# Four homes for the input rows of state-only tiles, normalised in one batch, with the state products one block later

### Which function is being tuned?

```python
x = x + attn(layernorm(x))
x = x + ffn(layernorm(x))

def attn(x):                                   # 16 heads of 64
    mixed = x @ W_qkv.T                        # 3072 columns
    q, k, v = split(silu(causal_conv4(mixed)), 3)
    z, beta = x @ W_z.T, sigmoid(x @ W_b.T)
    g = -exp(A_log) * softplus(x @ W_a.T + dt_bias)
    q, k = l2norm(q) / 8, l2norm(k)
    # per head, over time:
    S = S * exp(g_t) + outer(k_t, v_t * beta_t)
    o_t = q_t @ S
    return (rmsnorm(o) * silu(z)) @ W_out.T

def ffn(x):                                    # complex product, W unfolded from two small factors
    return concat(xr @ Wr.T - xi @ Wi.T + br, xr @ Wi.T + xi @ Wr.T + bi)
```

### What does the change do?

In state-only tiles x and its normalised form get four homes each: s_xa0, s_xa1 and two of the four s_x2 buffers for x, s_lnx0, s_lnx1 and the two s_ln2 buffers for the normalised form (these are otherwise used by own tiles only). All four pieces of the next tile are measured by the end of the K blocks, their reciprocal deviations come in one batch on ScalarE instead of two, and the pieces are normalised early in the V blocks. The transposes of x go out behind V blocks 1 and 3 instead of 1 and 6, behind the v transpose of that block instead of ahead of it; each k transpose goes out in its own V block instead of two blocks ahead. The state products of block i come one block later, so that blocks 4 to 7 fall into the next tile. At the start, the loads of the first four pieces of x go ahead of the constants, and VectorE builds the factors of the feed-forward weights after the second K pair instead of ahead of the first. The diff, cut to its core:

```diff
+    def xhome(self, m):
+        return m % 4 if m // 4 <= self.npre else m % 2
+    def lnhome(self, m):
+        return m % 4 if 1 <= m // 4 <= self.npre else m % 2
...
-    bnA = sb("s_bnA", [128, 2, 16], F32)
+    bnA = sb("s_bnA", [128, 4, 16], F32)
...
+    xhomes = [xa[0], xa[1], x2[0], x2[1]]
+    lnhomes = [lnx[0], lnx[1], ln2[0], ln2[1]]
...
# tensor_program, K blocks of the next tile, then V blocks
             if u > 0 and late is None:
-                state(u - 1, 5)
+                state(u - 1, 4)
             conv(u, K_)
...
-                    state(u, i - 3)
+                    if i > 3:
+                        state(u, i - 4)
...
# scalar_program
-            if m < 4:
-                act.wait_ge(sem("v_stat"), 2 * m + 2)
-                rstd(bnA[:, m % 2:m % 2 + 1, :], "a_rstd", 2 * m)
-            else:
-                act.wait_ge(sem("v_stat"), 2 * m + 4)
-                rstd(bnA, "a_rstd", p.rstd1(m) - 2)
+            n = 1 if m < 4 else 4 if m // 4 <= NPRE else 2
+            act.wait_ge(sem("v_stat"), 2 * (m + n))
+            rstd(bnA[:, m % 4:m % 4 + n, :], "a_rstd", p.rstd1(m) - 2)
...
                 silu_v(u, 4)
-                ln1_rstd(m + 2)
                 silu_v(u, 5)
...
# vector_program
         ln1_norm(0)
+        ln1_norm(1)
         ln1_stats(2)
-        ln1_norm(1)
+        ln1_norm(2)
         ln1_stats(3)
-        ln1_norm(2)
         ln1_norm(3)
-        diag(2)
-        factors()
         diag(3)
...
             if u > 0 and not p.own(u - 1):
+                kscale(u - 1, 6)
                 kscale(u - 1, 7)
...
             halo_out(u, K_)
+            if u == 0:
+                factors()
...
-            elif u > 0:
+            kpair(4)
+            if u > 0 and late is None:
                 chain_tile(u - 1)
-            kpair(4)
...
             halo_out(u, K_ + 2)
+            if not p.own(u):
+                ln1_stats(m)
...
-            ln1_stats(m)
+            if p.own(u):
+                ln1_stats(m)
             ln1_stats(m + 1)
+            if not p.own(u):
+                ln1_stats(m + 2)
+                ln1_stats(m + 3)
...
                 kscale(u, 1)
+                ln1_norm(m + 2)
+                ln1_norm(m + 3)
                 halo_in(u, V_ + 4)
                 pre_copy(u, V_ + 4)
                 halo_out(u, V_ + 2)
-                ln1_stats(m + 2)
-                ln1_stats(m + 3)
...
                 kscale(u, 4)
-                ln1_norm(m + 2)
-                ln1_norm(m + 3)
                 kscale(u, 5)
-                kscale(u, 6)
...
# sync_program
         x_load(1)
+        x_load(2)
+        x_load(3)
         const("c_i128f", i128f, d_i128)
...
-        x_load(4)
-        x_load(5)
+        for m in range(4):
+            x_load(p.xnext(m))
         const("c_g1", fg1, d_g1)
...
-                k_turn(u - 1, 7)
                 v_turn(u - 1, 7)
...
-                k_turn(u, 0)
-                k_turn(u, 1)
                 for i in range(8):
+                    k_turn(u, i)
                     weights(u, V_ + i)
-                    if i == 1:
-                        x_turn(m)
-                        x_turn(m + 1)
                     if i >= 1:
                         v_turn(u, i - 1)
-                    if i < 5:
-                        k_turn(u, i + 2)
-                    if i == 6:
-                        x_turn(m + 2)
-                        x_turn(m + 3)
+                    if i in (1, 3):
+                        x_turn(m + i - 1)
+                        x_turn(m + i)
```

More of the change, by code:

```diff
@@ L174, in silu, with xprev, xnext, lnprev @@
         return self.dpos[(u, cc)] + 1
+    def xhome(self, m):
+        return m % 4 if m // 4 <= self.npre else m % 2
+    def lnhome(self, m):
+        return m % 4 if 1 <= m // 4 <= self.npre else m % 2
+    def xprev(self, m):
+        return [i for i in range(m) if self.xhome(i) == self.xhome(m)]
+    def xnext(self, m):
+        return next((i for i in range(m + 1, 4 * self.nt) if self.xhome(i) == self.xhome(m)), 4 * self.nt)
+    def lnprev(self, m):
+        return [i for i in range(m) if self.lnhome(i) == self.lnhome(m)]
     def xsem(self, m):
-        return (f"x{m}", 16) if m in (2, 3) else (f"x{m % 2}", 16 if m < 2 else 16 * (m // 2))
+        return (f"x{self.xhome(m)}", 16 * len(self.xprev(m)) + 16)
     def turned(self, m):
-        return ("a_first", m + 1) if m < 4 else (f"xturn{m % 2}", 16 * (m // 2 - 1))
+        if m < 4:
+            return ("a_first", m + 1)
+        return (f"xturn{self.lnhome(m)}", 16 * len([i for i in self.lnprev(m) if i >= 4]) + 16)
     def rstd1(self, m):
-        return 2 * m + 2 if m < 4 else 8 + 2 * (m // 2 - 1)
+        t = m // 4
+        if t == 0:
+            return 2 * m + 2
+        if t <= self.npre:
+            return 8 + 2 * t
+        return 8 + 2 * self.npre + 4 * (t - self.npre - 1) + 2 * (m % 4 // 2 + 1)
 def build_program():
@@ L300, in xrow @@
         return d_x[m * 128:(m + 1) * 128, :]
-    def xbuf(m):
-        return x2[m - 2] if m in (2, 3) else xa[m % 2]
+    xhomes = [xa[0], xa[1], x2[0], x2[1]]
+    lnhomes = [lnx[0], lnx[1], ln2[0], ln2[1]]
     def chunk(c):
@@ L578, in tensor_program @@
             elif u > 0:
-                state(u - 1, 6)
+                state(u - 1, 5)
             proj(u, K_ + 3)
@@ L586, in tensor_program @@
             elif u > 0:
-                state(u - 1, 7)
+                state(u - 1, 6)
             proj(u, K_ + 4)
@@ L595, in tensor_program @@
                 attend(late, 6)
+            elif u > 0:
+                state(u - 1, 7)
             proj(u, K_ + 5)
@@ L898, in scalar_program @@
         ln1_rstd(1)
+        first_copy(0)
+        first_copy(1)
         ln1_rstd(2)
-        first_copy(0)
         ln1_rstd(3)
-        first_copy(1)
         first_copy(2)
@@ L1015, in ln1_stats @@
                 return
-            bn = bnA[:, m % 2, :]
+            bn = bnA[:, m % 4, :]
             dve.wait_ge(sem(p.xsem(m)[0]), p.xsem(m)[1])
[L1018 to L1021, removed]
+            if m >= 4:
+                dve.wait_ge(sem("v_norm"), m - 3)
+            dve.bn_stats(out=bn[:, 0:6], in_=xhomes[p.xhome(m)][:, 0:512])
+            dve.bn_stats(out=bn[:, 6:12], in_=xhomes[p.xhome(m)][:, 512:1024]).then_inc(sem("v_stat"), 1)
             dve.wait_ge(sem("v_stat"), 2 * m + 1)
@@ L1027, in ln1_norm @@
                 return
-            bn = bnA[:, m % 2, :]
+            bn = bnA[:, m % 4, :]
             dve.wait_ge(sem("a_rstd"), p.rstd1(m))
-            if m >= 2:
-                dve.wait_ge(sem(p.turned(m - 2)[0]), p.turned(m - 2)[1])
-            dve.tensor_scalar(out=lnx[m % 2], in0=xbuf(m), scalar1=bn[:, 12:13],
+            if p.lnprev(m):
+                before = p.turned(p.lnprev(m)[-1])
+                dve.wait_ge(sem(before[0]), before[1])
+            dve.tensor_scalar(out=lnhomes[p.lnhome(m)], in0=xhomes[p.xhome(m)], scalar1=bn[:, 12:13],
                               scalar2=bn[:, 15:16], op0=ALU.subtract,
@@ L1298, in ln2_norm @@
                 dve.wait_ge(sem(f"x2turn{n % 2}"), 16 * (n // 2))
+            elif NPRE:
+                last = p.turned(4 * NPRE + 2 + n)
+                dve.wait_ge(sem(last[0]), last[1])
             dve.tensor_scalar(out=ln2[n % 2], in0=x2[c], scalar1=bn[:, 12:13],
@@ L1717, in x_load @@
                 return
-            if m >= 4:
-                sp.wait_ge(sem("v_norm"), (m - 4 if m in (4, 5) else m - 2) + 1)
-            sp.dma_start(out=xbuf(m), in_=xrow(m)).then_inc(sem(p.xsem(m)[0]), 16)
+            if p.xprev(m):
+                sp.wait_ge(sem("v_norm"), p.xprev(m)[-1] + 1)
+            sp.dma_start(out=xhomes[p.xhome(m)], in_=xrow(m)).then_inc(sem(p.xsem(m)[0]), 16)
         def weights(u, cc):
@@ L1750, in x_turn @@
             sp.dma_start_transpose(out=lnxT[u % 2][:, :, chunk(c)],
-                                   in_=lnx[m % 2]).then_inc(sem(f"xturn{m % 2}"), 16)
-            x_load(m + 2)
+                                   in_=lnhomes[p.lnhome(m)]).then_inc(sem(p.turned(m)[0]), 16)
+            x_load(p.xnext(m))
         def k_turn(u, i):
@@ L1776, in xr_load @@
             elif c < 2:
-                sp.wait_ge(sem("v_norm"), c + 3)
+                sp.wait_ge(sem("v_norm"), 4 * NPRE + c + 3)
             else:
@@ L1794, in sync_program @@
         x_load(1)
+        x_load(2)
+        x_load(3)
         const("c_i128f", i128f, d_i128)
         const("c_cw", cw.rearrange("p a b -> p (a b)"), d_cw)
-        x_load(2)
         const("c_prow", prow[:, 0:2], d_prow)
-        x_load(3)
         const("c_sel", sel, d_sel)
```

### What did one profiled run look like?

How to read it: one execution, slowest core, us unless ns; L and a number is a source line. 1 busy time by engine, 2 the same in 40 slices (tenths; PEclk the granted TensorE clock), 3 DMA queues, 4 the chain that set the end, 5 groups by cost and what they waited for, 6 DMA issues and landing times.

```text
span 835.4 us, 16682 instructions; the slowest of 8 cores (794.0 to 835.4 us)
## 1 busy us (share of the span) xinstructions
PE 678.2 (81%) x4562; PEld 307.5 (37%) x4562; DVE 408.2 (49%) x871; ACT 374.9 (45%) x586; POOL 119.6 (14%) x198
## 2 busy tenths in 40 slices
PE   0499698698789779469988979987897998997666
PEld 0244243243234234124434434443443443443222
DVE  4346424424424414225457545567654455765375
ACT  1256355345346336145565666255345715554110
POOL 2210000000000001003333320133022012220100
PEclk9899989889989979789999989999999999999779
DMA  6978957745655767997998837246563826156013
GB/s 154 230 140 162 209 120 172 145 128 143 160 140 142 160 152 132 180 196 147 182 217 197 180 100 213 71 109 144 131 168 92 215 70 111 46 127 191 13 26 126
DMA packets 157425, 119.87 MB, mean 143 GB/s; under 512 B 120076, under 2 KB 121374, under 8 KB 157328
## 3 DMA queue, kind: packets, MB, share of 16 engines
q1 hardware_dynamic: 146384, 103.19, 50.4%
q0 software_dynamic: 10944, 15.53, 12.5%
HBM read 87.51 MB, written 15.32 MB: 123 GB/s over the span
## 4 chain that ended last, share of the span: by engine, by line
PE 62%; DMA 11%; issue 8%; DVE 7%; SPq 6%; ACT 4%; DVEq 1%; ACTq 0%; POOLq 0%
PE pRG L376 30%; PE pRG L390 11%; DMA s_vt<-s_v 5%; PE pRG L556 5%; PE pRG L523 5%; DMA s_lnxT<-s_lnx 3%; SPq L1750 2%; PE pO L474 1%; PE pG L418 1%; DVE s_Sx L1235 1%; PE pA L439 1%; DMA s_rr<-gsel 1%; PE pO L489 1%; SPq L1759 1%; PE pG L402 1%
## 5 line engine op out<-in xcount | busy, mean ns | idle before, releaser
L376 PE MATMUL pRG<-s_lnxT,s_w 128*128 128x512 bf16 x1408 | 351.0, 396 | 3.4 <-ACT s_v L792 2.8
L376 PEld LDWEIGHTS pRG<-s_lnxT,s_w 128*128 128x128 bf16 x1408 | 134.5, 101 | 165.6 <-issue 29.6
L390 PE MATMUL pRG<-s_pre,s_diag 128*128 128x512 bf16 x608 | 159.9, 386 | 23.7 <-DVE s_pre L1091 19.1
L1091 DVE CAST s_pre<-pRG 128x512 bf16<-128x512 f32 x76 | 52.5, 691 | 195.2 <-PE pRG L376 194.6
L390 PEld LDWEIGHTS pRG<-s_pre,s_diag 128*128 128x128 bf16 x608 | 56.7, 99 | 91.9 <-issue 36.8
L770 ACT CAST s_pre<-pRG 128x512 bf16<-128x512 f32 x76 | 44.5, 586 | 74.9 <-PE pRG L376 74.9
L792 ACT ACTIVATE s_v<-pRG 128x512 bf16<-128x512 f32 x64 | 37.7, 597 | 60.6 <-DMA s_vt<-s_v 31.7
L780 ACT ACTIVATE s_k<-pRG 128x512 bf16<-128x512 f32 x64 | 38.2, 597 | 37.7 <-PE pRG L390 36.9
L1200 DVE TENSOR_TENSOR s_kt<-s_kt,s_ekT 128x512 bf16<-128x512 bf16 x64 | 45.3, 741 | 13.7 <-DMA s_kt<-s_k 13.1
L523 PE MATMUL pRG<-s_wout,s_og 128*128 128x512 bf16 x192 | 48.5, 411 | 4.0 <-DVE s_og L1273 4.0
L556 PE MATMUL pRG<-s_wbig,s_ln2T 128*128 128x512 bf16 x192 | 46.3, 398 | 6.3 <-DVE s_x L1285 3.7
(11 more groups left out here) (130 smaller groups left out, 747.3 us busy)
## 6 DMA issues: line engine op xcount, KB each, us to landing
s_w<-wscr SPq DMA_DIRECT2D x144, 256.0 KB, 3.0
s_xa<-x SPq DMA_DIRECT2D x30, 512.0 KB, 5.6
s_w<-wcat POOLq DMA_DIRECT2D x32, 256.0 KB, 6.0
wscr<-s_w SPq DMA_DIRECT2D x32, 256.0 KB, 5.1
s_x<-x SPq DMA_DIRECT2D x14, 512.0 KB, 5.1
y<-s_x SPq DMA_DIRECT2D x12, 512.0 KB, 3.1
s_eb<-escr POOLq DMA_DIRECT2D x12, 256.0 KB, 5.0
s_wout<-woutd POOLq DMA_DIRECT2D x8, 256.0 KB, 6.9
```

The source lines that it names most:

```text
L376: ins = pe.matmul(ps, wr[i % NW][:, chunk(dc)], lnxT[u % 2][:, dc, :], start=(dc == 0), stop=(dc == 7))
L390: ins = pe.matmul(ps, dg[:, cc, chunk(tap)], pre[:, i % NB, tap:tap + 512], start=(tap == 0), stop=(tap == 3))
L1091: dve.tensor_copy(out=pre[:, i % NB, 3:515], in_=pR[p.bank[(u, cc)]]).then_inc(sem("v_pre"), 1)
```

### How fast was the old version?

| | us |
|---|---|
| time, median of 3 runs (range) | 839.13 (838.81 to 839.25) |
| the profiled execution's own time | 837.15 |
| its span on the slowest core (core 5) | 835.4 |
| spans of the even cores 0, 2, 4, 6 | 794.2, 794.2, 794.0, 796.6 |
| spans of the odd cores 1, 3, 5, 7 | 829.5, 835.0, 835.4, 833.1 |
| TensorE busy on core 5 | 678.2 (81%) |
| core 5, 180 to 250 us: TensorE busy; granted clock | 58.27 of 70.00; 0.93 |
| core 5, 25 to 110 us: DMA share; GB/s | 0.88; 183 |
| core 5, the wait for the first copy to s_pre (L1091) ahead of the first convolution | 7.5 |
| core 6, the same wait | 7.8 |

### Did it help?

The edit saved 1.7% of the run time.

The changed kernel takes 826.01 us (median of 4 runs, 822.45 to 826.65) beside 839.19 us for the kernel before in the same job: a ratio of 0.9834, 95% interval 0.9806 to 0.9863. It is 13 us faster; 44 us were forecast. In some later executions one die ran at a lower granted clock and several per cent longer; medians and ratios leave those out, and of the run with the states put back only the two undisturbed executions, 833.11 and 833.86 us, are used.

A forecast was written before the change was run, and what follows sets the result against it. Odd cores set the end; winning 40, some 8 and 4 us, about 52, brings them to 783 us. Then the even cores bound it: 796.6 less 4, and 3 between span and timed run, gives 795 us, range 780 to 814.

The forecast's parts named there:

- the one on the transposed v: Odd cores' state-only tiles, TensorE's wait for transposed v before the state products: a third of the 32.2 us stays.
- 40 of 60.4 us: Odd cores' state-only tiles: 40 us won of TensorE's waits for transposed v (32.2 us) and next x (28.2 us).
- the later states: State-only tiles: the state products move one block, about 3 us, later, leaving the v transposes more time.
- The premise: State-only tile: the 4.76 us hole arises because v's transpose stands behind two x transposes on the sync queue.
- the count: V blocks of a state-only tile: twenty transposes of 1.2 us each queue in about eight blocks of 3 us.
- this tile gains less: State-only tiles 0 and 4, the first and fifth: they gain less than the others; no separate size given.
- The wait for the next x: End of the odd cores' state-only tiles, before the gates: nearly all of the 28.2 us wait should go.
- The even cores: They gain only at the start, factors no longer ahead of the first copy: 4 of 7.8 us wait counted.
- The way to slower that was feared: VectorE waits for later K transposes ahead of copies freeing TensorE: 3 us in five tiles, 854 us; slower 0.03.
- 4 of 7.5 us: Start of the odd cores: 4 us of the 7.5 us there counted as won.
- the 8 us for slow matmuls after holes: Odd cores' state-only tiles: some 8 us won because matmuls after TensorE's holes run slow, 3.42 us against 1.90.
- Both limits: TensorE limits the odd cores' state-only tiles; at most some 39 us can be won before even cores set the end.

### Why was the prediction wrong?

The direction was right, the size was not: 795 us (780 to 814) were forecast, 826.0 measured. The step that failed is the one on the transposed v. The prediction said that of TensorE's 32.2 us of wait for it a third would stay, because the state products come a block later and v goes out ahead of the first pair of x. It grew to 47.9 us instead (48.8 on core 5, where the 32.2 were read). With the wait for the next x, 40 of 60.4 us were to go on that core; 11.6 went.

**Main cause: the x transposes were moved within the V blocks, whose sync queue is full, and not out of them.** In the changed kernel's third tile SyncE, the engine that issues the transposes, does so back to back from 202.54 to 231.8 us. Each transpose takes 1.2 us of it, and a pair of x with its two loads about 4 us. Wherever a pair stands, the next v goes out that much later: 7.4 us after the v ahead of it at the first pair, and TensorE waits 4.48 us there and 3.29 us at the second pair, where it had waited 4.76 us for v and 4.55 us for x before. Eight V blocks at the queue's pace without x, 3.3 us each, and two pairs of x make about 34 us, an estimate from these traces; 34.8 us passed from the first V projection to the tile's end. Three runs show the cause. With the x transposes moved on into the K blocks, where the queue has pauses, v goes out every 3.3 us, that stretch falls to 26.4 us, and the waits in this tile fall from 7.8 to 1.5 us; the kernel gains 10 us. Adding 40 transfers of 16 bytes to the queue in the V blocks costs 14 us and takes back all that the change had won. Giving ScalarE four v buffers leaves the waits at 48.8 us. Busy DMA engines are not the reason here: with the x transposes in the K blocks their share was 0.98, higher than the 0.83 beside the stops. What the prediction had right in this step is the later states: with them put back to their old block, waits for v are 59.5 us and the kernel takes 833 to 834 us.

The premise was misread as well. The prediction put the 4.76 us hole before the change down to the pair of x ahead of v on the queue. ScalarE had that v ready only about 204.6 us and it went out at 206.05, so the order was worth about 1.5 us of the hole; the rest was the late v and the transfer of some 5 us.

The prediction had the count: twenty transposes of 1.2 us in eight blocks of 3 us. It is 24 us of 24, before eight weight loads of 0.4 us and four loads of x of 0.5. That sum says that the queue alone fills the blocks; that a third of the wait would stay follows from none of its numbers. The Trainium skill, DMA: Bandwidth & Descriptors, in its rules for kernel authors, says that spreading DMAs over issuing engines gains no bandwidth and saves only the sequencer's issue time, and in the same rules that two streams of DMA transposes must be serialised. The runs here bear out that issue time alone can be the limit (16-byte transfers, 14 us); the second rule no run here shows, and x transposes on a second engine's queue were not tried because of it.

**A second hole was taken for the same one.** 14.2 of the 32.2 us lay in the fifth state-only tile, where the loads of s_wout, weights for the own tiles, fill the DMA engines (share 1.23 in the changed kernel); the change does nothing to that, and the stop there was 15.5 us after. With these loads spread over four tiles' K blocks, the waits there were 6.9 us and the kernel 8 us faster than the changed one. The prediction said only that this tile gains less. Its 40 us lie some 10 below the whole 28.2 and two thirds of 32.2 us, about what this tile would have given (two thirds of its 14.2), so this hole kept time from being won but is not what made the sum too large: in the other four tiles the wait for v rose on core 5 from 18.0 to 33.7 us.

**A cost that the prediction left out.** With v late, the last two blocks of the fifth tile run into the first own tile, and ScalarE, with two v buffers, waits for their transposes ahead of the new tile's gates. VectorE gets the gates 10.7 us after TensorE began them, and what follows the five tiles takes core 5 468.1 us instead of 463.8 (0.2 to 6.2 us more on the four odd cores). With four v buffers VectorE has them after 3.8 us, and what follows the tiles takes 462.6 us.

**The terms that held.** The wait for the next x, 28.2 us, was forecast to go nearly whole and went whole. It freed little, because the V blocks were held elsewhere: a tile in the middle of core 5 won 2.7 to 4.1 us. The even cores were forecast 4 us faster by the later factors: their wait of 6.8 to 7.8 us for the first copy vanished, and their spans fell by 2.7 to 10.9 us, 7.6 on average. The way to slower that was feared, VectorE waiting for the turned k, cost TensorE nothing: VectorE did stand idle 6.22 us for it in the third tile, but TensorE's wait for the scaled k went from 2.5 us on core 5 to none.

**The terms that did not.** At the odd cores' start 4 of 7.5 us were counted. The wait for the first copy went there too, but TensorE waits 2.4 to 5.7 us for the factors later, and the first tile of the odd cores won only 1.6 to 4.0 us. Two further loads of x stand ahead of the factors' constants, whose last load took 15.8 us from 28.3 us on (9.9 us from 26.5 us before); that these loads of x are the reason was not tried alone. Of the 8 us for slow matmuls after holes about 2 came: over the five tiles TensorE's busy time, for the same work, went from 1.1 us more to 4.5 us less on the four odd cores, 1.8 less on average. The third tile still has two long holes, eight matmuls after the first of them take 3.52 us against 1.90, and the granted clock of its V blocks is 0.90. Where the holes went, this term came in full: with the x transposes in the K blocks, four v buffers and s_wout loaded earlier, the busy time fell by 10.4 us.

**Both limits were seen rightly.** Once the x transposes were out of the V blocks, v had four buffers and s_wout came earlier, the kernel took 793.4 us, the odd cores 776 to 784 us in the profiled execution (783 forecast), and an even core with 792.0 us set the end. So the 39 us were there to be won, and these three edits were enough for it. How much of the 32 us belongs to each is less sure: singly they gave 10, 7 and 8, and the interval of each is wider than the differences between them. That 793.4 lies next to the 795 forecast says nothing for the forecast, which was for a kernel without these edits.

### What carries over to other kernels?

An in-order queue that issues transfers is an engine with a busy time: add its issues up for the stretch in question, and if the sum reaches the stretch, moving an issue within it only moves the hole; move it to a stretch where the queue pauses. Before a total of waits goes into a sum, split it by place: one long stop in a tile with other traffic is not the same wait as the short ones beside it. When a consumer is moved later by one block, follow the tail into the next tile, since the same late transfers then stand ahead of that tile's first work.

### What did the runs show of the hardware?

Even a tiny transfer costs its issuing queue time: four transfers of 16 bytes took 1.58 us of SyncE's queue, 0.4 us each, and 40 of them cost the kernel 14 us; a load of 512 KB took 0.5 us to issue, a transpose 1.2 us. These times are not fixed: with the DMA share at 1.23, single issues of transposes took 4.55 and 6.34 us; with the loads of s_wout taken out of that tile none took more than 2.33 us, so the queue stood behind the DMA engines there. And a DMA share of 0.98 alone did not hold TensorE: with the x transposes in the K blocks it worked 26.97 of 30 us beside that share at a granted clock of 1.00, where the changed kernel, at a share of 0.83, had 26.27 of 35 us and a clock of 0.90. That is a mean: right after its 4.48 us stop the granted clock was 0.55 from 214.5 to 218.2 us, near the lower of the two levels (1.2 and 2.4 GHz), and 0.99 from there to 225.
